# Expert stage of a vision-transformer layer: a second Gelu writes three high halves of the first block, and the sorts of later blocks move by one block

### What is the reference?

```python
h = tok(x)                                   # patches x W, cls token, positions: 64 images x 37 tokens x 192
h = h + attn(layernorm(h))                   # 12 heads, causal, LoRA on both projections
h = h + ffn(layernorm(h))

def ffn(x):                                  # 3 experts, the best one per image
    scores = softmax(mean(x, axis=1) @ Wg.T)
    sel = top_k(scores, 1)
    h = gelu(einsum('bth,ehf->betf', x, W1) + b1, approximate=False)   # 192 -> 768
    y = einsum('betf,efh->beth', h, W2) + b2                           # 768 -> 192
    return einsum('beth,be->bth', y, scores * one_hot(sel))
```

### What does the change do?

In the first block, ScalarE runs a second Gelu for chunks 1, 3 and 5, which writes the f16 high half from PSUM; VectorE's cast of these chunks is gone, and its subtraction waits for both Gelus. The sort of a block from the third on is placed in ScalarE's stream after chunks 0, 1 and 2 of the block just ahead of it, where it was after chunks 0, 2 and 4 of the block two ahead; so the first block has no sorts between its Gelus.

```diff
+        DIRECT = ((0, 1), (0, 3), (0, 5))
...
             def gelu(j, m, e):
+                if (j, m) == DIRECT[0]:
+                    act.wait_ge(hid_padded, 1)
                 act.wait_ge(hid_done, j * FM + m + 1)
                 if j > 0 or m >= 2:
                     act.wait_ge(hid_low, j * FM + (m - 1))
+                if (j, m) in DIRECT:
+                    act.activation(hid_hl[:, j % 2, 0, m, 0:BW], gelu_ps[m][:, 0:BW], ACT.Gelu,
+                                   bias=b1_sb[:, at(e * FM + m, 1)], scale=1.0 / SPLIT).then_inc(hid_direct, 1)
                 act.activation(hid[m % 2][:], gelu_ps[m][:, 0:BW], ACT.Gelu, bias=b1_sb[:, at(e * FM + m, 1)],
                                scale=1.0 / SPLIT).then_inc(gelu_done, 1)
...
             for j in range(BLOCKS):
                 for m in range(FM):
                     gelu(j, m, e[j])
-                    if m % 2 == 0 and j + 2 < BLOCKS:
-                        to = (j + 2) * BI + m // 2 * TI
+                    if m < BT and 1 <= j < BLOCKS - 1:
+                        to = (j + 1) * BI + m * TI
                         sort(range(to, to + TI))
...
                 dve.wait_ge(gelu_done, j * FM + (m + 1))
-                dve.tensor_copy(hh, hid[m % 2][:]).then_inc(hid_high, 1)
-                dve.wait_ge(hid_high, j * FM + (m + 1))
+                if (j, m) in DIRECT:
+                    dve.wait_ge(hid_direct, DIRECT.index((j, m)) + 1)
+                else:
+                    copied = j * FM + m + 1 - sum(d < (j, m) for d in DIRECT)
+                    dve.tensor_copy(hh, hid[m % 2][:]).then_inc(hid_high, 1)
+                    dve.wait_ge(hid_high, copied)
                 dve.tensor_tensor(hl, hid[m % 2][:], hh, ALU.subtract).then_inc(hid_low, 1)
```

More of the change, by code:

```diff
@@ L280, in vit_layer @@
         hid_low = sem("hid_low")
+        hid_direct = sem("hid_direct")
         h_gathered = [sem(f"h_gathered{i}") for i in range(GATHERS)]
```

### What did one profiled run look like?

One profiled execution on the slowest core, in us unless ns is written; L12 is line 12 of the kernel. 1 busy time (PEld: TensorE's weight loads), 2 busy tenths in 40 slices (PEclk: granted clock), 3 DMA queues, 4 the chain that ended last, 5 costly groups with the idle time before them and its releaser, 6 DMA issues.

```text
span 289.2 us, 9242 instructions
## 1 busy us (share of the span) xinstructions
PE 275.9 (95%) x3398; PEld 227.8 (79%) x3398; DVE 226.4 (78%) x548; ACT 146.6 (51%) x334; POOL 180.2 (62%) x216
## 2 busy tenths in 40 slices
PE   8989899999999999999999999999989999999996
PEld 4877779898888979798979887864657788788885
DVE  0267739898998979798989897957789978987772
ACT  0244254756656565838484725323665546554330
POOL 0244634766767595757575735220588988889892
PEclk9999799999999999999999999999999999999999
DMA  4779803030120303030100010010012222232222
GB/s 178 231 253 419 243 15 121 1 95 27 44 81 7 115 2 118 5 118 5 26 2 25 1 26 3 2 42 0 5 48 75 58 67 62 62 77 63 60 58 64
DMA packets 13148, 21.00 MB, mean 73 GB/s; under 512 B 4106, under 2 KB 10582, under 8 KB 12850
## 3 DMA queue, kind: packets, MB, share of 16 engines
q1 hardware_dynamic: 9672, 17.56, 18.5%
q0 software_dynamic: 2160, 2.39, 3.5%
q10 hardware_dynamic: 1274, 0.48, 0.7%
HBM read 16.09 MB, written 4.31 MB: 71 GB/s over the span
## 4 chain that ended last, share of the span: by engine, by line
PE 51%; DVE 24%; ACT 10%; issue 8%; DMA 5%; DVEq 1%; ACTq 0%; POOL 0%; SPq 0%; POOLq 0%
PE turn_ps L952 7%; PE att_ps L952 6%; PE work_ps L938 5%; PE score_ps L938 5%; PE att_ps L791 4%; ACT k_x L543 4%; DVE row_max L1049 4%; PE work_ps L740 4%; DMA early<-in_x 4%; DVE v_bd L1039 3%; PE score_ps L761 3%; DVE row_sum L1061 3%; DVE prob L1054 2%; PE score_ps L681 2%; PE score_ps L753 2%
## 5 line engine op out<-in xcount | busy, mean ns | idle before, releaser
L414 POOL TENSOR_TENSOR prob<-prob,inv_sum 128x444 f32<-128x444 f32 x32 | 29.8, 933 | 43.5 <-DVE inv_sum L1066 43.5
L489 POOL DMA_INDIRECT staged<-h_rows,row_i x27 | 34.2, 1266 | 8.1 <-issue 6.9
L548 ACT ACTIVATE prob<-prob 128x444 f32<-128x444 f32 x32 | 18.3, 573 | 41.0 <-DVE prob L1054 41.0
L1251 DVE TENSOR_TENSOR early<-hid,early 128x333 f16<-128x333 f32 x54 | 33.4, 618 | 1.9
L1249 DVE CAST early<-hid 128x333 f16<-128x333 f32 x54 | 25.5, 472 | 9.3 <-ACT hid L657 8.6
L703 PE MATMUL work_ps<-tok_hl,x_room 128*128 128x192 f16 x324 | 31.1, 253 | 0.0
L740 PE MATMUL work_ps<-qkv_hl,xn_room 128*128 128x192 f16 x320 | 30.1, 246 | 0.5 <-DVE v_bd L1039 0.5
L703 PEld LDWEIGHTS work_ps<-tok_hl,x_room 128*128 128x128 f16 x324 | 28.4, 101 | 0.2
L952 PE MATMUL turn_ps<-w_hl,early 128*128 x252 | 26.0, 247 | 1.9 <-DVE early L1251 1.4
L740 PEld LDWEIGHTS work_ps<-qkv_hl,xn_room 128*128 128x128 f16 x320 | 26.1, 98 | 1.8 <-DVE v_bd L1039 0.7
L435 POOL TENSOR_TENSOR x_room<-early,x_room 128x1332 f16<-128x1332 f32 x9 | 24.5, 2717 | 3.4 <-ACT x_room L569 3.4
(11 more groups left out here) (136 smaller groups left out, 588.0 us busy)
## 6 DMA issues: line engine op xcount, KB each, us to landing
early<-in_x SPq DMA_DIRECT2D x11, 666.0 KB, 4.4
staged<-in_w SPq DMA_DIRECT2D x1, 2304.0 KB
out<-staged SPq DMA_DIRECT2D x75, 30.0 KB
staged<-in_w SPq DMA_DIRECT2D x1, 1728.0 KB
h_rows<-h SPq DMA_DIRECT2D x10, 144.0 KB
early<-in_tok_w SPq DMA_DIRECT2D x1, 576.0 KB, 4.0
early<-in_w_in SPq DMA_DIRECT2D x1, 576.0 KB, 4.2
staged<-h_rows,row_i POOLq DMA_INDIRECT x27, 3.6
```

Source lines behind the costliest of these rows:

```text
L414: pool.tensor_tensor(pr, pr, inv_sum[i % 2][:].unsqueeze(2).broadcast_to([128, HEADS, TOK]), ALU.mult).then_inc(prob_ready, 1)
L489: pool.indirect_dma_start(h_slot[:, t, :], None, h_rows[:], bass.IndirectOffsetOnAxis(ap=row_i[:, t:t + 1], axis=0), bounds_check=ROWS - 1 ...
L1251: dve.tensor_tensor(hl, hid[m % 2][:], hh, ALU.subtract).then_inc(hid_low, 1)
```

### How fast was the old version?

| | |
|---|---|
| median of 3 runs | 289.9 us (289.35 to 290.18) |
| profiled execution, its own time | 291.14 us |
| its span | 289.2 us |
| TensorE busy in the span | 275.9 us (95%) |
| VectorE | 226.4 us (78%) |
| ScalarE | 146.6 us (51%) |
| GpSimd | 180.2 us (62%) |
| mean granted TensorE clock | 0.994 |

### What did the forecast say?

The prediction took TensorE to set the end from 217.5 us, with at most 1.8 us to be had ahead of that, at the expert stage's start. An unbroken stretch 1.1 us sooner gave 289.9 - 1.1 = 288.8 us, range 288.1 to 289.8.

### What happened to the run time?

New time over old: 0.9971, so close to no change.

| | before | after |
|---|---|---|
| median of 14 runs | 290.14 us (289.35 to 290.60) | 289.07 us (288.76 to 290.43) |
| ratio, 95% interval | | 0.9971 (0.9960 to 0.9982) |
| span of the profiled execution | 289.2 us | 286.9 us |
| last low half of the first block, after the first hidden product | 8.66 us | 7.39 us |
| first output product that waits for a take, after the same | 13.43 us | 12.30 us |

The change makes the kernel faster by 0.29%, which is 0.84 us (0.52 to 1.16). The two spans differ by more, 2.3 us. Of that, 204.07 - 202.61 = 1.46 us lies ahead of the expert stage: in this one execution of before the granted TensorE clock was 0.94 of full speed from 30 to 60 us, and 1.00 there in the execution of after.

What follows compares the result with a forecast made beforehand.

Steps and rivals of the forecast that it cites:

- The last low half of the first block comes 1.28 us sooner, by the move of the sorts: First block: without sorts the Gelus run at VectorE's pace; the last low half ends near 211.45 us instead of 212.73.
- Second Gelus and saved casts cancel within 0.2 us: First block: 3 x 0.53 us more on ScalarE, three casts of about 0.35 us fewer on VectorE, in one two-buffer loop.
- Three sorts in a row hardly starve VectorE in the second block: Second block: Gelu and sort together take 1.5 us, about what VectorE needs for a chunk there.
- The unbroken stretch starts 1.1 us sooner: Second block: VectorE's first take comes about 1.1 us sooner, and with it TensorE's unbroken stretch, which began at 217.50 us.
- Most of this reaches the end: After the unbroken stretch starts: TensorE's work is unchanged, so most of the 1.1 us reaches the end, giving 288.8 us.
- The way to a slower kernel, that sorts make the take of every block late: Later blocks: 0.3 us lost in each of 7, 2.1 us in all, about 290.9 us; slower given chance 0.06.
- its two likelier cases: Whole kernel: faster by over 0.3%, chance 0.58; within 0.3%, chance 0.36.

### Why was the prediction right, and where a step missed?

The main cause of the gain is that three sorts left ScalarE's stream between the Gelus of the first block. With the sorts moved alone, the expert stage, from its first hidden product to VectorE's last take of an output, lasted 81.84 us, as with the whole change (81.83), against 82.72 us before, and the time fell to 0.9973 (0.9954 to 0.9992) of before. With the second Gelu alone the ratio was 0.9991 (0.9977 to 1.0005), and the first block was no shorter. The steps below are timed from the first hidden product too. The last low half is VectorE's last subtraction of the first block, for which TensorE waits; a take frees a bank for TensorE's next output. TensorE's unbroken stretch begins with the first output product that waits for a take, and from there to the end TensorE is busy nearly all the time.

- *The last low half of the first block comes 1.28 us sooner, by the move of the sorts.* Right in its sum: 1.27 us (8.66 to 7.39 us). The sorts alone brought 0.90 us of it (7.76 us), and the second Gelu the other 0.37 us.
- *Second Gelus and saved casts cancel within 0.2 us.* With the sorts still in the first block they do: with the second Gelu alone its last low half came at 8.68 us, where it was 8.66. In the changed kernel, without these sorts, the step missed: there the second Gelu brings this low half 0.37 us forward. The wait for a sort in the second block takes that back: with and without it the first output product that waits for a take starts at 12.30 us.
- *Three sorts in a row hardly starve VectorE in the second block.* This step missed. VectorE's second cast there sat idle for 0.61 us behind the sort after chunk 0. With the sorts one chunk later that wait was gone, and TensorE's unbroken stretch could start at 11.78 us instead of 12.30.
- *The unbroken stretch starts 1.1 us sooner.* Right in its sum, and in part by luck: 1.13 us (13.43 to 12.30 us). The starving was left out, and so was something of the other sign. Ahead of the first take VectorE sat idle for 0.95 us behind ScalarE, and for nothing before; but the three casts that stand there took 1.63 us instead of 2.52, as they met GpSimd's work at other moments. The two nearly cancel. That the shorter casts made up for the wait is read from the two traces; no run takes it apart.
- *Most of this reaches the end.* Right, less 0.24 us: the stage fell by 0.89 us. The prediction took TensorE's work behind this point as unchanged, and it was (665 matmuls in both, TensorE busy for 68.72 us before and 68.56 after); but VectorE and GpSimd now met at other moments. In the last block VectorE's casts took up to 0.95 us beside GpSimd's gathers, and TensorE waited 0.51 us for a take. Without the last three gathers these casts took 0.34 us and the stage was 0.43 us shorter.
- *The way to a slower kernel, that sorts make the take of every block late,* did not come: after its start TensorE's products waited for one take only, in the last block, which has no sort. The wait of 0.20 us that the prediction built on was one of a weight load, in a stretch where TensorE's products left no gap (busy for 12.60 of 12.60 us).

The forecast time was 288.8 us, from 289.9; measured were 289.07 us beside 290.14. By the medians the gain was 1.07 us, by the ratio 0.84 us, against the forecast 1.1. The ratio, a gain of 0.29% (0.18 to 0.40), lies on the line of 0.3% that the prediction drew between its two likelier cases, so the runs do not tell which of them came.

### What carries over to other kernels?

Work that is not urgent, put into the stream of an engine on the start-up path, delays what waits for that engine: here taking three sorts out brought the first block's last low half 0.90 us forward. Move such work to where that engine has slack before adding work that unloads its neighbour. When one engine hands over to another in turn, giving a step from one to the other can gain nothing while other work holds up the same two-buffer loop: the second Gelu was worth nothing beside the sorts (8.68 against 8.66 us), and 0.37 us at the end of the first block without them. And after a shift of about a microsecond, look at what now runs at the same time further on: here a part of the gain at the start was lost to a collision of casts and gathers 60 us later.

### What did the runs show of the hardware that was not expected?

A cast of 128x333 from f32 to f16 on VectorE took 0.34 us by itself. In the last block of the changed kernel three casts took 0.95, 0.85 and 0.73 us; they started 0.42, 0.53 and 0.64 us into an indirect gather of GpSimd (1.24 us) and ended 0.13 to 0.14 us after it. Not every cast inside a gather is long: a block earlier two that started 0.17 and 0.22 us into one (at 265.68 and 268.42 us) took 0.34 us. A cast that started 0.22 us into a bias addition of GpSimd took 0.72 us and ended 0.20 us after it. Leaving the last three gathers out brought all casts of the last block to 0.34 us, so these gathers are shown to bring the long casts; how much of that is the gathers themselves, and how much the bias additions that then fall elsewhere, is not shown.

The Trainium skill, in "SBUF — State Buffer", section "Who interferes with whom", says that a cast can, when its operands allow it, run in a mode that uses a pair of ports that VectorE shares with GpSimd, and that whichever comes first holds it for its whole instruction. The trace agrees that the three long casts are held up to about the gather's end. It does not agree for the whole of the gather: two casts inside one took 0.34 us, and one that ended only 0.13 us after a gather, though it needs 0.34 us alone, does not look as if it had waited for all of it. GpSimd's spans are rough in this profile, so the exact moment is not shown.
